# LSTM over embedded trajectories: how the weights are turned, what is loaded first, and how the first POI rows are looked up

### What does this kernel compute?

```python
rp = concatenate([region_tbl[region_idx], poi_tbl[poi_idx]], -1)          # 8 + 4 columns
nv = concatenate([rp @ W_rp + b_rp, coords @ W_co + b_co], -1)            # 32 + 8 columns
conv = elu(conv1d(nv, conv_w) + conv_b)                                   # 3 taps: 8 steps, 32 columns
emb = tanh(concatenate([car_tbl[car_idx], week_tbl[week_idx], time_tbl[time_idx]], -1))   # 27 columns
x = concatenate([conv, broadcast(emb)], -1)
h = lstm(x, Wih0, Whh0, bih0, bhh0)      # per step: g = x @ Wih.T + h @ Whh.T + bias, i f g o of 256 each
h = lstm(h, Wih1, Whh1, bih1, bhh1)
return ((h[:, -1] @ W1 + b1) @ W2 + b2) @ W3 + b3
```

### What was edited?

1. A weight's rows are scaled in SBUF (`scale_rows` on ScalarE, in place; `scale_wx` on VectorE), and the scaled rows are turned by plain transposes against the identity. The diagonals are gone.
2. SyncE sends the first half of W2 ahead of everything; W1 goes first on ScalarE's queue. The region indices follow W2's half; the second half of W2 comes after Whh0. The biases move towards the end, the convolution's weights to SyncE's queue.
3. The first part's POI indices came as eight loads that spread each row over 64 partitions (160 KB each). Now one small load brings them as 10 rows of 512, VectorE wraps and clips them, five products with a 0/1 matrix spread them over the partitions (`spread_poi`), and VectorE compares each bank with the partition's number. `product_w12(1)` waits for this. `poi_rows` moves ahead of the second half of the products of W1 and W2.
4. The opening cell of layer 0 takes the embeddings' part of its gates as later cells do, by a VectorE sum, instead of by a second product into the bank.
5. Row maxima of Wih1 and Whh1 are taken before the band is put; eight products on the identity stand ahead of the first turn on TensorE (`WARM_UP`).

```diff
 @ SyncE
+            load_w2(0)
             load(idx_raw["region"][:, 0:GR, :], rows_of("r_region_idx", 0, GR), first_idx_in)
             sp.wait_ge(small_zeroed, 1)
...
-            load(w1_nat[:, :, :], d["W1"].rearrange("(a p) n -> p a n", p=P), w1_in)
-            w2_rows = d["W2"].rearrange("(k p) n -> p k n", p=P)
-            for half in range(2):
-                cols = slice(half * (D2 // 2), (half + 1) * (D2 // 2))
-                load(w2[:, :, cols], w2_rows[:, :, cols], w2_in[half])
-            load(w_nat[0][:, :, :], d["Whh0"].rearrange("(m p) k -> p m k", p=P), w_in[0])
+            load(poi_flat[:, :], d["r_poi_idx"][0:NCOL, :].rearrange("b t -> (b t)").rearrange("(r n) -> r n", n=NCOL),
+                 poi_flat_in)
             for side in range(SIDES):
                 load(poi_tbl[side * POI:(side + 1) * POI, :], d["poi_tbl"], poi_tbl_in)
+            load(w_nat[0][:, :, :], d["Whh0"].rearrange("(m p) k -> p m k", p=P), w_in[0])
+            load_w2(1)
+            load(wx_nat[:, :, 0:D_X], d["Wih0"].rearrange("(m p) k -> p m k", p=P), wx_in)
...
-                    load(poi_all[side * POI:(side + 1) * POI, :, :].rearrange("k b t -> k (b t)")[:, cols],
-                         poi_rows_of[side:side + 1, cols].partition_broadcast(POI)[:, 0, :], poi_all_in)
 @ ScalarE
             nc.scalar.preload_act_table(ACT.Sigmoid)
+            load(w1_nat[:, :, :], d["W1"].rearrange("(a p) n -> p a n", p=P), w1_in)
...
-            def diagonal1():
-                act.wait_ge(prep, 9)
-                for m in range(M):
-                    nc.scalar.activation(diag[1][:, m, :], ident[:, :], ACT.Copy, scale=row_scale[:, 1, m:m + 1]
-                                         ).then_inc(diag_ready[1], 1)
+            def scale_rows(i, begin=0, end=M):
+
+                layer = 0 if i == 0 else 1
+                act.wait_ge(prep, (4, 9)[layer])
+                for m in range(begin, end):
+                    nc.scalar.activation(w_nat[i][:, m, :], w_nat[i][:, m, :], ACT.Copy,
+                                         scale=row_scale[:, layer, m:m + 1]).then_inc(w_scaled[i], 1)
...
-                        if layer == 0 and not s.opening:
+                        if layer == 0:
                             act.wait_ge(gate_sum, count)
                             source = gates[0][:, j, g, :]
...
-            for m in range(4, K2):
+            scale_rows(0, 0, M // 2)
+            put_w12(4)
+            scale_rows(0, M // 2, M)
+            put_w12(5)
+            repeat_wx()
+            for m in range(6, K2):
                 put_w12(m)
...
-            diagonal1()
+            scale_rows(1)
             put_head_hi(0)
...
             act.wait_ge(bias_ready, 1)
+            scale_rows(2)
             first, *others = opening_cells(STEPS)
             cell_acts(first)
 @ VectorE
+            def poi_indices():
+
+                dve.wait_ge(poi_flat_in, DMA)
+                nc.vector.tensor_scalar(poi_wrap[:, :], poi_flat[:, :], 0.0, float(POI), ALU.is_lt, ALU.mult
+                                        ).then_inc(poi_step, 1)
...
             def poi_one_hot():
...
+                for i in range(POI_PIECES):
+                    dve.wait_ge(poi_spread_acc, i + 1)
+                    nc.vector.tensor_scalar(columns[:, i * NCOL:(i + 1) * NCOL], spread_bank(i), poi_number[:, 0:1], None,
+                                            ALU.is_equal).then_inc(poi_hot_put, 1)
...
             small_indices()
+            poi_indices()
+            poi_one_hot()
+            poi_parts()
             week_lookup()
             row_maxima(0)
             row_scales(0)
-            poi_parts()
-            add_biases()
-            poi_one_hot()
+            scale_wx()
+            put_poi()
+            row_maxima(1)
+            row_maxima(2)
             put_band()
             put_conv_bias()
+            row_scales(1)
+            add_biases()
             put_wx_lo()
-            put_poi()
             put_wh_lo(0)
-            row_maxima(1)
-            row_maxima(2)
-            row_scales(1)
...
+            dve.wait_ge(emb_gates_odd_put, M // 2)
             cell(first)
             put_head_lo(1)
             elu(1, slice(0, HALF), (0, slice(HALF, NCOL)), ())
-            dve.wait_ge(emb_gates_odd_put, M // 2)
             cell(second)
 @ TensorE
                 if m == 1:
-                    pe.wait_ge(small_put, 1)
+                    pe.wait_ge(poi_hot_put, POI_PIECES)
...
-                        mm = nc.tensor.matmul(aux[:, WH_BANKS[i][a], b * P:(b + 1) * P],
-                                              w_nat[i][:, m, k * P:(k + 1) * P], diag[layer][:, m, :],
-                                              start=True, stop=True)
+                        mm = nc.tensor.transpose(aux[:, WH_BANKS[i][a], b * P:(b + 1) * P],
+                                                 w_nat[i][:, m, k * P:(k + 1) * P], ident[:, :])
...
+            def spread_poi():
+
+                pe.wait_ge(poi_spread_ready, 1)
+                pe.wait_ge(poi_row_put, 1)
+                for i in range(POI_PIECES):
+                    if i == 4:
+                        pe.wait_ge(small_put, 1)
+                    nc.tensor.matmul(spread_bank(i), poi_spread[:, i, :], poi_row[:, :], start=True, stop=True
+                                     ).then_inc(poi_spread_acc, 1)
...
                         if layer == 0:
-                            mm = nc.tensor.matmul(bank, wx[:, rows], x_in[:, s.t, :], start=True,
-                                                  stop=s.first and not s.opening)
-                            if s.opening:
-                                mm = nc.tensor.matmul(bank, we[:, rows], emb_in[:, :], start=False, stop=True)
+                            mm = nc.tensor.matmul(bank, wx[:, rows], x_in[:, s.t, :], start=True, stop=s.first)
...
             pe.wait_ge(ident_ready, 1)
-            turn_small()
+            for _ in range(WARM_UP):
+                nc.tensor.matmul(aux[:, 2, 0:P], ident[:, :], ident[:, :], start=True, stop=True)
             pe.wait_ge(w1_in, DMA)
...
+            turn_small()
+            spread_poi()
             pe.wait_ge(w1_put, 2)
             pe.wait_ge(b1_in, DMA)
             for m in range(4):
                 product_w12(m)
             turn_proj()
-            turn_biases()
+            poi_rows()
             for m in range(4, K2):
                 product_w12(m)
+            turn_biases()
             band()
-            turn_wx([(band_put, 1), (conv_bias_put, 1), (bias_ready, 1), (conv_bias_put, 1)])
-            poi_rows()
+            turn_wx([(band_put, 1), (conv_bias_put, 1), (bias_ready, 1), (poi_put, SIDES)])
             turn_wh(0, [(wx_lo_put, 1), (wx_lo_put, 2), (wx_lo_put, 4)])
```

### Where does the old version spend its time?

One profiled execution on the slowest core, in us unless ns is written; L12 is line 12 of the kernel. 1 busy time (PEld: TensorE's weight loads), 2 busy tenths in 40 slices (PEclk: granted clock), 3 DMA queues, 4 the chain that ended last, 5 costly groups with the idle time before them and its releaser, 6 DMA issues.

```text
span 1082.9 us, 14328 instructions
## 1 busy us (share of the span) xinstructions
PE 1063.0 (98%) x4899; PEld 508.3 (47%) x4899; DVE 741.8 (69%) x1148; ACT 510.8 (47%) x738; POOL 326.6 (30%) x338
## 2 busy tenths in 40 slices
PE   7899999999999999999999999999999999999998
PEld 5654444444445444444445444444444444444444
DVE  5878776765867586666867767667676857666553
ACT  2555444454555454434554554345554544444432
POOL 7660255624410065533440045552450000000000
PEclk9999999999999999999999999999999999999999
DMA  9510010000101011000111001000010101000001
GB/s 247 146 21 1 2 32 3 2 1 2 31 1 39 2 14 22 2 1 2 15 19 40 1 5 31 3 2 1 2 31 1 40 1 30 1 0 1 1 1 39
DMA packets 32168, 22.59 MB, mean 21 GB/s; under 512 B 20239, under 2 KB 24423, under 8 KB 32103
## 3 DMA queue, kind: packets, MB, share of 16 engines
q1 hardware_dynamic: 20848, 20.53, 6.7%
q0 software_dynamic: 9984, 1.12, 2.6%
q10 hardware_dynamic: 1271, 0.08, 0.1%
HBM read 11.21 MB, written 4.19 MB: 14 GB/s over the span
## 4 chain that ended last, share of the span: by engine, by line
PE 92%; DVE 3%; issue 2%; ACT 1%; SPq 1%; DMA 1%; ACTq 0%; DVEq 0%
PE acc L1355 52%; PE acc L1346 29%; PE acc L1337 5%; PE aux L1457 2%; PE acc L1190 1%; PE aux L1270 1%; PE aux L1205 1%; SPq L443 1%; DMA w<-in_L_rec_W 1%; PE aux L1447 0%; DVE neg_part L1009 0%; PE aux L1304 0%; DVE row_max L871 0%; ACT gates L747 0%; PE aux L1219 0%
## 5 line engine op out<-in xcount | busy, mean ns | idle before, releaser
L1355 PE MATMUL acc<-h_part,wh 128*128 128x512 f16 (+1 forms) x2688 | 656.1, 380 | 1.6 <-DVE h_part L1087 1.6
L1355 PEld LDWEIGHTS acc<-h_part,wh 128*128 128x128 f16 x2688 | 245.1, 98 | 321.9 <-issue 55.7
L1346 PE MATMUL acc<-h_part,wh 128*128 128x512 f16 (+1 forms) x1488 | 358.5, 379 | 0.0
L747 ACT ACTIVATE gates<-acc,gate_bias,unscale 128x512 f32<-128x512 f32 x254 | 196.4, 777 | 318.9 <-PE acc L1355 300.0
L747 ACT ACTIVATE gates<-gates,gate_bias,unscale 128x512 f32<-128x512 f32 x242 | 189.1, 811 | 147.7 <-DVE gates L1036 147.0
L1346 PEld LDWEIGHTS acc<-h_part,wh 128*128 128x128 f16 x1488 | 144.6, 98 | 177.1 <-issue 4.7
L570 POOL DMA_INDIRECT feat<-in_L_rec_region_tbl,region_idx x160 | 166.1, 1038 | 168.2 <-PE acc L1355 136.7
L1036 DVE TENSOR_TENSOR gates<-acc,emb_gates 128x512 f32<-128x512 f32 x242 | 160.7, 686 | 47.1 <-PE acc L1355 43.0
L570 POOL DMA_INDIRECT feat<-in_L_rec_poi_tbl,poi_idx x120 | 122.1, 1018 | 112.3 <-PE acc L1355 100.0
L1337 PE MATMUL acc<-x_in,wx 96*128 96x512 f32 (+1 forms) x248 | 137.4, 560 | 2.9 <-ACT gates L747 0.9
L1083 DVE TENSOR_TENSOR h_full<-gates,tanh_c 128x512 f32<-128x512 f32 x120 | 82.7, 689 | 75.3 <-ACT tanh_c L752 73.0
(11 more groups left out here) (149 smaller groups left out, 345.5 us busy)
## 6 DMA issues: line engine op xcount, KB each, us to landing
out<-y SPq DMA_DIRECT2D x16, 256.0 KB, 2.1
x_in<-conv_hi SPq DMA_DIRECT2D x56, 64.0 KB
feat<-in_L_rec_region_tbl,region_idx POOLq DMA_INDIRECT x160, 6.4
w<-in_L_rec_W SPq DMA_DIRECT2D x2, 1024.0 KB, 7.4
w_nat<-in_L_rec_Whh SPq DMA_DIRECT2D x2, 1024.0 KB, 12.3
w<-in_L_rec_W SPq DMA_DIRECT2D x1, 2048.0 KB, 14.9
feat<-in_L_rec_poi_tbl,poi_idx POOLq DMA_INDIRECT x120
x_in<-conv_lo SPq DMA_DIRECT2D x28, 64.0 KB
```

Of the source, the lines that this page charges most:

```text
L747: nc.scalar.activation(gates[layer][:, j, g, :], source, ACT.Tanh if g == GATE_G else ACT.Sigmoid, bias=gate_bias[:, layer, m:m + 1], scal ...
L1346: mm = nc.tensor.matmul(bank, wh[:, 1, a, c, rows], h_part[0][:, s.write_slot, b, c, :], start=(c == 0 and a == b == HI), stop=(s.first an ...
L1355: mm = nc.tensor.matmul(bank, wh[:, own_w, a, c, rows], h_part[layer][:, s.read_slot, b, c, :], start=False, stop=(c == HK - 1 and a == LO))
```

### How fast was the old version?

| what | before |
| --- | --- |
| median of 3 runs | 1086.89 us (1084.98 to 1087.41) |
| profiled execution, its time / its span | 1084.69 us / 1082.9 us |
| granted TensorE clock | 1.00 over the span and in every stretch of the first 80 us |
| TensorE busy, of the span | 1063.0 us (98%) |
| VectorE / ScalarE / GpSimd busy | 741.8 / 510.8 / 326.6 us |
| TensorE / VectorE / ScalarE busy in the first 80 us | 68.76 / 54.75 / 36.35 us |
| DMA throughput from 10 to 40 us | 137 to 367 GB/s |
| first gather issued; first product of W1 and W2 begins | 4.67 us; 9.43 us |
| one ScalarE copy of 128x257 | 0.37 us |
| one VectorE sum of 128x512 from PSUM | 0.69 us |

### What was expected?

TensorE, the long pole of the opening and 98% busy after it, passes each microsecond gained or lost to the end. Gains of 2.8 + 1 + 0.8 - 1 = 3.6 us gave 1083.3 us, range 1078.5 to 1087.5.

### Did it help?

The kernel needs nearly the same time, 0.15% more.

The changed kernel takes 1087.25 us (median of 31 runs, 1086.33 to 1088.80); the kernel before took 1085.97 us in as many runs (1084.14 to 1087.41). The ratio is 1.0015 with a 95% interval of 1.0009 to 1.0020: slower by 0.15%. The profiled execution took 1088.25 us with a span of 1086.5 us, 3.6 us more than the span of before; the medians differ by 1.3 us. Single runs of one kernel lie up to 2.5 us (after) and 3.3 us (before) apart. So the traces show where time moves, and the medians how much of it counts.

The account below looks back on a forecast made before the run.

Parts of the forecast that it names:

- The step that failed: Opening: W1 and W2, sent first, land some 3 us sooner; spreading products, one-hot copies and their wait take about that again.
- region indices queue behind W2: Opening: region indices queue behind W2, so gathers begin about 3 us later; the turn of the rows stays near 35 us.
- The rest of the sum: Behind the turn of the rows: 2.8 + 1 + 0.8 - 1 = 3.6 us gained.
- A turn of 16 blocks: Weight turns on TensorE: 0.15 us a block instead of 0.24, 1.4 us gained for each matrix.
- The row maxima: VectorE's row maxima of two matrices, 4.39 us at 38.40, move into its idle time; 1 us counted as gain.
- two of the three turns: Opening, TensorE: two matrix turns of 1.4 us gain each lie on the path, 2.8 us in the sum.
- The opening cell: TensorE's six embedding products go, 1.4 us, less 0.6 for banks VectorE must free; 0.8 us gained in the sum.
- waiting for h: Second cell: h was ready 2.0 us before it; now the cell waits about 1 us, a loss.
- the scaling, about 3 us: ScalarE scales eight rows of Whh1, about 3 us, just before the opening cell's gates; counted against the gain.
- The rival in the forecast: Opening: later indices hold the gathers, last rows land 5 us later, TensorE idles before the turn; about 1089 us, slower 0.11.

### Why was the prediction wrong?

The forecast was 1083.3 us, 3.6 us (0.33%) below the 1086.89 us that the kernel before had then shown in three runs, with a range of 1078.5 to 1087.5. In 31 runs the kernel before has a median of 1085.97 us. The time was 1087.25 us, 0.15% slower than before (ratio 1.0015, interval 1.0009 to 1.0020). The number lies inside the range by 0.25 us; the direction is wrong.

**The main cause is the load order.** The first half of W2 (1 MB) is sent ahead of the small index loads on the same queue, and W1 (512 KB) beside it on ScalarE's. The week indices, 8 KB, land 8.3 us after their issue, at 11.1 us; before, VectorE had them at 4.8. TensorE's program needs them early: it turns them, VectorE wraps the POI indices, TensorE spreads them, and only then come the products of W1 and W2. These begin at 16.7 us instead of 9.4. Put back alone, the indices ahead of W2, the changed kernel takes 1083.11 us (ratio to before 0.9974). Done alone to the kernel before, W2 and W1 first, that kernel takes 1090.93 us, 5.3 us more. Both ways the order costs: 4.1 us when it is undone, 5.3 us when it is done alone (there W1's place is in it too). Against it stand the 2.5 to 3.7 us that the rest of the change wins, and 1.3 us are left as a loss.

**The step that failed** was the statement that W1 and W2, sent first, would land some 3 us sooner and the spreading would take about that much again, so that TensorE would start as before. None of its parts held. W1, sent first, landed at 7.4 us instead of 6.4, and the first half of W2 at 8.6 instead of 9.3, so there was no lead of 3 us. The spreading cannot begin before the indices are there, and from the landing of the week indices to the first product of W1 and W2 it is 5.6 us of small steps. Even with the indices ahead of W2 those products begin at 11.6 us, 2.2 us later than before. The forecast saw the region indices queue behind W2 and charged it, at 3 us, to the gathers alone. The first gather is 7.0 us later (11.70 us for 4.67), yet no gather held TensorE up at the turn of the rows; the wait fell on TensorE's first real work, which stood behind the same indices in its program.

**The rest of the sum was nearly right, as a total, and in part by luck.** It said 3.6 us less. With the bulk first on both sides, the rest of the change is worth 1090.93 - 1087.25 = 3.7 us; with the indices first on both sides, 1085.59 - 1083.11 = 2.5 us. Term by term it is less tidy, and no run undoes the transposes, the row maxima or the spreading alone, so what follows is read from single traces. A turn of 16 blocks fell from 3.81 to 1.91 us, 1.9 instead of the forecast 1.4 (0.12 a block, where the forecast read 0.15 from a row of four), but the part ahead of the embeddings' products was partly idled away: TensorE waits there 2.40 us for VectorE's low parts, 1.00 before. The row maxima left the chain as forecast, and the 0.97 us that TensorE waited ahead of the turn of Wih1 are gone. The forecast counted two of the three turns; the last, of Whh1, gave 1.8 us more, and the fourth cell lost it again: there TensorE waits for VectorE's sums and ScalarE's gates. VectorE's sums of that cell begin at 98.7 us for 94.3, and a faster TensorE only waits for them.

**The opening cell** was forecast to gain 0.8 us on TensorE and to lose about 1 us waiting for h. Both terms came out near nothing: the cell's products took 2.65 us for 2.79, and the second cell waited 0.16 us for h. With the opening cell as before and all else as changed, the kernel took 1090.55 us, 3.3 us more, since ScalarE now scales eight rows (3.3 us) just ahead of the gates and holds the banks unless VectorE empties them. The forecast had the scaling, about 3 us, but charged it to the wait for h, and not to the banks of the opening cell.

**The rival in the forecast**, that late indices would hold the gathers and cost 5 us before the turn of the rows (1089 us), had the right source and the wrong way: the turn was indeed 5.9 us later (41.09 for 35.22), but because TensorE's own earlier work was late.

**The clock** is at most a small part. In the trace it stood at 0.50, its lower level of 1.2 GHz, from 8.1 to 21.8 us and again from 55.9 to 59.3. The first 16 products of W1 and W2 took 9.7 us there and the second 16, at full pace, 7.2; but in the kernel before it was 8.9 and 7.2, so the new loss in them is 0.8 us. The runs of the changed kernel with a mean granted clock of 0.992 to 0.994 and those with 0.998 took the same time (medians 1087.2 and 1087.4 us). With 31 dummy products in the waits the kernel took 1087.69 us, no less; in its profiled run the clock was 1.00 throughout the opening, but only 3 of its 11 runs had a mean of 1.00, and they took 1086.25 to 1087.84 us.

The Trainium skill, in "DMA: Bandwidth & Descriptors", section "Queues, rings and completion order", states that each DMA engine takes the descriptors of one queue's ring in order and changes in turn between the queues. The traces agree as far as they show it: the week indices issued behind 1 MB on their own queue took 8.3 us, with W2 behind them but W1 still on the other queue 4.1 us, and with both W1 and W2 behind them on their own queue, in the kernel before, 2.5 us.

### What carries over to other kernels?

A small load at the head of a chain of dependent steps goes out before the bulk, even when the bulk is what the busiest engine needs first; ask for each early load which engine's program stands behind it, not only who reads it. Where engines run programs of fixed order, a late input costs at the first step that stands behind it, so follow each wait through the whole program. A saving on one engine counts only up to where another takes over the pace; here the 1.8 us that the last turn won on TensorE were lost to VectorE and ScalarE in the fourth cell.

### What did the runs show of the hardware?

- The 8 KB week indices took 8.3 us from issue to landing behind a 1 MB load on their queue with the 512 KB of W1 on the other. They took 4.1 us with that load behind them and W1 still on the other queue, and 2.5 us with both behind them on their own.
- W1, 512 KB, landed 6.6 us after its issue with 1 MB issued beside it on the other queue, 4.6 us with that load issued 2.4 us later, and 3.7 us in the kernel before, where it stood ahead of that load on the same queue.
- A plain fp32 transpose of 128x128 is recorded as one instruction and comes every 0.12 us (16 in 1.91 us); the product with a diagonal was recorded as two and took 0.24 us (16 in 3.81 us). The Trainium skill's page "TensorE: Matmul & The Clock Gate", section "Terms", calls transpose mode four times faster for fp32 and does not say than what; here it is two times against the fp32 product.
- TensorE's first work runs at about half the later pace even where the profile grants 1.00. In the run with more dummy products the first 34 records, all alike, took 6.53 us, while 28 more of them a little later took 3.29 us; and the first 16, alone, took 3.55 us in the changed kernel. In the kernel before, the first tile of W1 and W2 came after 3.7 us and the next ones every 1.74 us, at a granted 1.00. In the profiled run of the changed kernel with the opening cell as before, the four spreading products took 1.86 us with the granted clock shown as 1.00, exactly as long as in the changed kernel at a shown 0.50.
- In the changed kernel's trace TensorE was idle from 5.1 to 7.4 us, and the granted clock fell to 0.50 at 8.1 us, while W1 was being turned; it rose at 21.8, with TensorE busy since 14.5. It fell again at 55.9 us, after 2.40 us of idle time ahead of the embeddings' products (the times are worked out from the means of stretches of 1 us). With more dummy products at the start the same wait of 2.40 us came ahead of the same products, and the clock stayed at 1.00. In the kernel before, with waits of 0.97 and 1.00 us in this part, it stayed at 1.00 too.
